# Attention of blocks 1 to 3 placed in new steps of a recurrence, and more zero matmuls between its steps

## The diff under test

- The pieces of attention of blocks 1 to 3 get new steps. In blocks 2 and 3 a unit of attention starts every six steps; its two pairs of row scores are three steps apart, and its column scores two steps apart.
- In blocks 2 and 3 row scores now use banks 2 and 3 and column scores banks 4 and 5; before, both used banks 2 to 5. Transposed keys go to bank 5, no longer bank 7.
- The splitting of rotated queries and keys into upper and lower float16 parts is cut: the keys at once, the queries in two halves, each with its own semaphores and step.
- The reciprocal norms of the attention rows are computed for tiles 0 to 2 and tile 3 apart.
- Most of the small head-norm operations on VectorE move from the end of a step to the gap before `h_hi`.
- The bias and the input products of the next eight steps are issued at steps of their own (`BIAS_AT`, `PIECES_AT`), no longer always behind steps 1, 5, 6 and 7 of eight.
- The zero matmuls of steps 0 to 95 go from 75 to 121: 20, 19 and 36 in the three stretches of 32 steps become 31, 44 and 46. Those of steps 96 to 126 stay at 96.

```diff
         QKV_W = {0: NQKV, 1: NQK, 2: NQK, 3: NQK}
-        KEY_BANKS = {0: 2, 1: 5, 2: 7, 3: 7}
+        KEY_BANKS = {0: 2, 1: 5, 2: 5, 3: 5}
         QT_BANKS = {0: (3, 5, 6, 7), 1: (6, 6, 7, 7), 2: (7, 7, 7, 7), 3: (7, 7, 7, 7)}
-        QT_HALF = {0: (0, 0, 0, 0), 1: (0, 1, 0, 1), 2: (1, 0, 0, 0), 3: (1, 0, 0, 0)}
-        ROW_BANKS = {0: (0, 1, 2, 3), 1: (2, 3, 4, 5), 2: (2, 3, 4, 5), 3: (2, 3, 4, 5)}
-        MQ_BANKS = {0: (7, 0, 5, 6), 1: (6, 7, 6, 7), 2: (7, 7, 7, 7), 3: (7, 7, 7, 7)}
-        COL_BANKS = {0: (1, 2, 3, 5), 1: (2, 3, 4, 5), 2: (2, 3, 4, 5), 3: (2, 3, 4, 5)}
+        QT_HALF = {0: (0, 0, 0, 0), 1: (0, 1, 0, 1), 2: (0, 0, 0, 0), 3: (0, 0, 0, 0)}
+        ROW_BANKS = {0: (0, 1, 2, 3), 1: (2, 3, 4, 5), 2: (2, 3, 2, 3), 3: (2, 3, 2, 3)}
+        MQ_BANKS = {0: (7, 0, 5, 6), 1: (7, 6, 7, 6), 2: (7, 7, 7, 7), 3: (7, 7, 7, 7)}
+        COL_BANKS = {0: (1, 2, 3, 5), 1: (2, 3, 4, 5), 2: (4, 5, 4, 5), 3: (4, 5, 4, 5)}
         PV_BANKS = {0: (6, 7, 0, 1), 1: (6, 7, 2, 3), 2: (6, 6, 6, 6), 3: (6, 6, 6, 6)}
         TURN_BANKS = {1: (6, 5, 6, 4), 2: (6, 6, 6, 6), 3: (6, 6, 6, 6)}
...
-        V_BANK = 7
+        V_BANK = 6
         SOON = 8
 
 
-        KEYS_AT = {1: 0, 2: 18, 3: 50}
-        KEYS_OUT_AT = {1: 1, 2: 20, 3: 52}
-        QT_AT = {1: (0, 0, 1, 1), 2: (18, 22, 28, 34), 3: (50, 54, 60, 66)}
-        QT_OUT_AT = {2: ((20, 21), (24, 25), (30, 31), (36, 37)), 3: ((52, 53), (56, 57), (62, 63), (68, 69))}
+        B2, B3 = (25, 31, 37, 43), (57, 63, 69, 75)
+        KEYS_AT = {1: 0, 2: 23, 3: 55}
+        KEYS_OUT_AT = {1: 1, 2: 24, 3: 56}
+        QT_AT = {1: (0, 0, 1, 1), 2: (22, 29, 35, 41), 3: (55, 61, 67, 73)}
+        QT_OUT_AT = {2: (("a23", "a25"), ("a30", "a31"), ("a36", "a37"), ("a42", "a43")),
+                     3: (("a56", "b57"), ("a62", "a63"), ("a68", "a69"), ("a74", "a75"))}
         QT_OUT_1 = {2: 2, 3: 3}
         QT_OUT_1_DVE = {0: 1, 1: 2}
-        ROWS_AT = {1: ((2, 3), (5, 7)), 2: ((21, 23), (27, 29), (33, 35), (39, 41)),
-                   3: ((53, 55), (59, 61), (65, 67), (71, 73))}
-        MAX_AT = {1: ((3, 4, 5, 6), (7, 8, 9, 10)), 2: tuple(tuple(b0 + 1 + g for g in range(KV)) for b0 in (21, 27, 33, 39)),
-                  3: tuple(tuple(b0 + 1 + g for g in range(KV)) for b0 in (53, 59, 65, 71))}
-        MQ_AT = {1: (7, 8, 11, 12), 2: (26, 32, 38, 44), 3: (58, 64, 70, 76)}
-        MQ_OUT_AT = {1: (8, 9, None, None), 2: (28, 34, 40, 46), 3: (60, 66, 72, 78)}
-        MQ_OUT_DVE = {1: (None, None, 12, 13)}
-        COLS_AT = {1: ((9, 10), (13, 14)), 2: ((29, 31), (35, 37), (41, 43), (46, 47)),
-                   3: ((61, 63), (67, 69), (73, 75), (78, 79))}
-        EXP_AT = {1: ((10, 11, 12, 13), (14, 15, 16, 17)), 2: ((30, 31, 32, 33), (36, 37, 38, 39), (42, 43, 44, 45), (47, 48, 49, 50)),
-                  3: ((62, 63, 64, 65), (68, 69, 70, 71), (74, 75, 76, 77), (79, 80, 81, 82))}
-        PV_AT = {1: ((14, 14), (17, 17)), 2: ((33, 34), (39, 40), (45, 46), (50, 51)), 3: ((65, 66), (71, 72), (77, 78), (82, 83))}
-        YT_AT = {1: (None, None, 19, None), 2: (35, 41, None, 52), 3: (67, 73, None, 84)}
-        YT_DVE_AT = {1: (15, 16, None, 19), 2: (None, None, 47, None), 3: (None, None, 79, None)}
-        TURN_AT = {1: (16, 17, 19, 20), 2: (36, 42, 48, 52), 3: (68, 74, 80, 84)}
-        NORM_AT = {1: (18, 20, 21, 22), 2: (38, 44, 50, 54), 3: (70, 76, 82, 86)}
-        Y_SQUARE_AT = {1: (19, 21, 22, 23), 2: (39, 45, 51, 55), 3: (71, 77, 83, 87)}
-        Y_SCALE_AT = {1: 24, 2: 56, 3: 88}
-        YN_AT = {1: 24, 2: 56, 3: 88}
-        YN_OUT_AT = {1: 25, 2: 57, 3: 89}
-        PROJ_AT = {1: 25, 2: 57, 3: 89}
-        X1_AT = {1: (26, 27), 2: (58, 59), 3: (90, 91)}
+        ROWS_AT = {1: ((2, 3), (5, 7)), 2: tuple((b0, b0 + 3) for b0 in B2), 3: tuple((b0, b0 + 3) for b0 in B3)}
+        MAX_AT = {1: ((3, 4, 5, 6), (7, 8, 9, 10)), 2: tuple((b0 + 1, b0 + 2, b0 + 4, b0 + 5) for b0 in B2),
+                  3: tuple((b0 + 1, b0 + 2, b0 + 4, b0 + 5) for b0 in B3)}
+        MQ_AT = {1: (7, 8, 11, 12), 2: tuple(b0 + 6 for b0 in B2), 3: tuple(b0 + 6 for b0 in B3)}
+        MQ_OUT_AT = {1: (8, 9, None, 14), 2: tuple(b0 + 7 for b0 in B2), 3: tuple(b0 + 7 for b0 in B3)}
+        MQ_OUT_DVE = {1: (None, None, 12, None)}
+        COLS_AT = {1: ((9, 11), (14, 16)), 2: tuple((b0 + 7, b0 + 9) for b0 in B2), 3: tuple((b0 + 7, b0 + 9) for b0 in B3)}
+        EXP_AT = {1: ((10, 11, 12, 13), (15, 16, 17, 18)), 2: tuple(tuple(b0 + 8 + g for g in range(KV)) for b0 in B2),
+                  3: tuple(tuple(b0 + 8 + g for g in range(KV)) for b0 in B3)}
+        PV_AT = {1: (15, 18), 2: tuple(b0 + 11 for b0 in B2), 3: tuple(b0 + 11 for b0 in B3)}
+        YT_AT = {1: (None, None, 19, 20), 2: tuple(b0 + 12 for b0 in B2), 3: tuple(b0 + 12 for b0 in B3)}
+        YT_DVE_AT = {1: (16, 17, None, None)}
+        TURN_AT = {1: (17, 19, 20, 21), 2: (39, 45, 51, 55), 3: (71, 77, 83, 87)}
+        NORM_AT = {1: (18, 20, 21, 23), 2: (40, 46, 52, 56), 3: (72, 78, 84, 88)}
+        Y_SQUARE_AT = {1: (19, 21, 22, 24), 2: (41, 47, 54, 57), 3: (73, 79, 85, 89)}
+        Y_SCALE_AT = {1: ("b23", "b25", "b25", "a26"), 2: ("b57", "a58", "b58", "b58"), 3: ("a87", "a88", "b88", "b90")}
+        YN_AT = {1: 26, 2: 58, 3: 90}
+        YN_OUT_AT = {1: 27, 2: 59, 3: 91}
+        PROJ_AT = {1: 27, 2: 59, 3: 91}
+        X1_AT = {1: (28, 31), 2: (60, 63), 3: (92, 93)}
         QKV_AT = {3: (21, 22)}
         QKV_OUT_AT = {3: (22, 23)}
         SQUARE_AT = 26
-        SUM_AT = 32
-        NORMS_AT = {2: tuple(n // 2 for n in range(QK_OPS)), 3: tuple(33 + n // 2 for n in range(QK_OPS))}
-        TRIG_A = {2: tuple(range(1, 9)), 3: (26, 27, 28, 29, 32, 33, 34, 35, 38, 39, 40, 41)}
-        TRIG_B = {2: (0, 4, 5, 6), 3: (27, 29)}
-        ADD_AT = {2: 11, 3: 45}
-        MUL_AT = {2: 14, 3: 46}
-        HI_AT = {2: (15, 16), 3: (47, 48)}
-        DUP_AT = {2: (17, 18), 3: (49, 50)}
-        LO_AT = {2: (17, 17), 3: (48, 49)}
+        SUM_AT = (34, 37)
+        NORMS_AT = {2: ("s0", "s0", "s0", "s1", "s2", "m3", "m4", "m5", "m6", "m7"), 3: tuple(f"m{38 + n}" for n in range(QK_OPS))}
+        TRIG_A = {2: tuple(range(1, 9)), 3: (28, 29, 32, 33, 34, 35, 38, 39)}
+        TRIG_B = {2: (0, 4, 5, 6), 3: (28, 29, 30, 31)}
+        ADD_AT = {2: (11, 13), 3: (43, 49)}
+        MUL_AT = {2: (14, 15), 3: (50, 51)}
+        HI_K_AT, HI_Q_AT = {2: 16, 3: 52}, {2: (15, 17), 3: (51, 58)}
+        DUP_K_AT, DUP_Q_AT = {2: 18, 3: 53}, {2: (20, 27), 3: (55, 59)}
+        LO_K_AT, LO_Q_AT = {2: 19, 3: 53}, {2: (19, 22), 3: (53, 66)}
         VALUES_AT = (3, 4, 5, 6)
         VALUES_OUT_AT = 7
+        HID_AT = (24, 24, 25, 55, 55, 66, 66, 69, 75, 81, 89, 96, 103, 111, 119, 127)
+        BIAS_AT = {1: 0, 2: 8, 3: 17, 4: 24, 5: 31, 6: 41, 7: 49, 8: 56, 9: 65, 10: 73, 11: 81, 12: 89}
+        PIECES_AT = {1: (1, 2, 3, 4), 2: (9, 10, 12, 13), 3: (19, 19, 20, 22), 4: (29, 29, 30, 30), 5: (32, 33, 35, 35),
+                     6: (41, 43, 44, 45), 7: (50, 50, 52, 53), 8: (61, 61, 62, 62), 9: (65, 67, 67, 70), 10: (75, 76, 77, 77),
+                     11: (82, 83, 84, 85), 12: (93, 93, 94, 94)}
+        for chunk in range(13, S // BANK_STEPS):
+            BIAS_AT[chunk] = BANK_STEPS * (chunk - 1)
+            PIECES_AT[chunk] = tuple(BANK_STEPS * (chunk - 1) + n for n in (4, 5, 6, 6))
         FMAX_AT, FROUND_AT, FCLIP_AT, FQ_AT, FQT_AT = 97, 101, 107, 110, 113
         LAST_SLOT = S - 1
 
         FILLER = (
-            0, 1, 1, 0, 0, 0, 0, 0, 0, 1, 1, 1, 0, 0, 0, 4, 0, 0, 1, 2, 0, 0, 0, 2, 0, 0, 1, 2, 1, 0, 1, 1,
-            0, 0, 0, 0, 0, 0, 0, 0, 0, 0, 2, 1, 0, 0, 0, 1, 0, 4, 0, 2, 0, 1, 0, 2, 0, 0, 1, 2, 1, 0, 1, 1,
-            0, 0, 0, 0, 0, 0, 0, 0, 0, 0, 2, 1, 0, 0, 0, 1, 0, 4, 2, 2, 0, 2, 1, 4, 0, 0, 4, 4, 2, 2, 1, 4,
+            0, 0, 2, 0, 1, 1, 2, 1, 1, 1, 2, 0, 0, 2, 2, 0, 2, 1, 0, 0, 0, 0, 0, 2, 3, 3, 1, 0, 3, 0, 1, 0,
+            2, 3, 1, 1, 0, 1, 3, 2, 1, 2, 0, 0, 2, 1, 1, 4, 0, 2, 0, 2, 2, 2, 0, 0, 3, 3, 1, 0, 3, 0, 1, 1,
+            3, 3, 1, 1, 0, 1, 1, 2, 1, 3, 0, 0, 1, 0, 1, 4, 0, 2, 1, 1, 1, 3, 0, 1, 3, 3, 1, 0, 3, 1, 1, 3,
             3, 4, 4, 4, 2, 2, 1, 4, 3, 4, 4, 4, 2, 2, 1, 4, 3, 1, 3, 4, 2, 2, 1, 4, 4, 4, 4, 4, 4, 4, 4,
...
+            def upper_q(k, h):
+                src, ts = turned_tiles(k, h, h + 1)
+                upper_free(k, h + 1)
+                A.activation(q_stack[:, k % 2, ts, :, :, 0:HD].rearrange("p t j g e -> p t (j g) e"), src[:, :, 0:HEADS, :],
+                             ACT.Copy).then_inc(hi_q, 1)
...
                 products_of(wh_hi, h_lo).then_inc(preact, 1)
-                chunk = t // BANK_STEPS + 1
+
+            def fill_next(t):
+                chunk = (t + 1) // BANK_STEPS + 1
                 if chunk < S // BANK_STEPS:
-                    if slot == 1:
-                        fill_bias(1 - dst)
-                    if slot == 5:
-                        pe.wait_ge(x1_ready, x1_needed(chunk))
-                    if slot in (5, 6):
```

(181 more changed lines are left out.)

29 lines of the change are left out of this document (12 added, 17 removed).

## What the kernel has to compute

```python
x = x + attn(cond(x, cond_1024), w_qkv, w_proj, q_gain)   # causal attention, 16 heads of 8, 4 KV heads, rotary
x = x + ffn(lstm(x, Wx, Wh, b), clips, w_gate, w_up, w_down)

def step(carry, xw_t):            # lstm, over the 128 positions, in order
    prev_h, prev_c = carry
    a = xw_t + prev_h @ Wh        # (16,128) @ (128,512)
    i, f, o = sigmoid(a[:, :H]), sigmoid(a[:, H:2*H]), sigmoid(a[:, 2*H:3*H])
    g = tanh(a[:, 3*H:])
    next_c = f * prev_c + i * g
    next_h = o * tanh(next_c)
    return (next_h, next_c), next_h
```

## Baseline

| what | value |
|---|---|
| median time | 337.89 us |
| span of the profiled execution | 333.5 us |
| time of the runs | 337.71, 337.89, 338.14 us |
| first and last gates tanh of the recurrence | 53.7 and 294.8 us from the span's start |
| TensorE matmul busy | 275.4 us, 83% of the span |
| VectorE busy | 229.1 us, 69% |
| ScalarE busy | 180.1 us, 54% |
| mean granted TensorE clock | 0.789 |
| gates tanh after waiting for the recurrence's matmuls | 66.3 us in 110 waits |

### Its profile

The page is one execution under the profiler, slowest core; times in us unless marked ns, Lnnn a source line. Parts: engine busy times, 40 slices in busy tenths (PEclk is TensorE's granted clock), DMA queues, the critical chain, the costliest instruction groups (busy, mean ns, idle before and its releaser), DMA issues.

```text
span 333.5 us, 9253 instructions
## 1 busy us (share of the span) xinstructions
PE 275.4 (83%) x3509; PEld 170.3 (51%) x3510; DVE 229.1 (69%) x1091; ACT 180.1 (54%) x560; POOL 45.1 (14%) x89
## 2 busy tenths in 40 slices
PE   6878798999989799999799999988788777849343
PEld 2445555866665577766566677554434444422100
DVE  4877966778788876765775766556575665567775
ACT  7547935655668766656535565434234232259580
POOL 6713320000010000000100000001000000006523
PEclk9999958796997855556955775599999999995755
DMA  4600000000000000000000000000000000000003
GB/s 112 176 3 3 3 0 2 3 2 2 4 4 2 0 3 2 3 3 2 2 0 3 2 3 3 2 0 2 3 0 2 1 3 2 0 3 0 0 0 126
DMA packets 3772, 4.04 MB, mean 12 GB/s; under 512 B 1168, under 2 KB 2448, under 8 KB 3728
## 3 DMA queue, kind: packets, MB, share of 16 engines
q1 hardware_dynamic: 3360, 3.28, 3.6%
q10 hardware_dynamic: 368, 0.16, 0.2%
HBM read 2.40 MB, written 1.05 MB: 10 GB/s over the span
## 4 chain that ended last, share of the span: by engine, by line
PE 46%; DVE 28%; ACT 16%; issue 6%; POOL 2%; DVEq 0%; ACTq 0%; POOLq 0%
PE bank L1327 15%; ACT tanh_c L947 5%; ACT gates_sb L942 4%; DVE prod L1840 4%; DVE h_hi L1848 4%; DVE gates_sb L1843 4%; PE bank L1148 4%; PE bank L1229 4%; PE bank L1391 4%; DVE neg_max L1624 2%; PE bank L1094 2%; PE bank L1103 2%; PE bank L1183 2%; PE bank L1057 2%; PE bank L1171 2%
## 5 line engine op out<-in xcount | busy, mean ns | idle before, releaser
L942 ACT ACTIVATE gates_sb<-bank 128x64 f32<-128x64 f32 x128 | 28.6, 224 | 68.4 <-PE bank L1327 66.3
L1327 PEld LDWEIGHTS bank<-h_hi,wh_hi 128*128 128x128 f16 x508 | 24.9, 103 | 72.7 <-DVE h_hi L1848 66.3
L1391 PE MATMUL bank<-ident_b,zero_w 128*128 128x512 bf16 x171 | 55.3, 420 | 0.0
L1327 PE MATMUL bank<-h_hi,wh_hi 128*128 128x16 f16 x508 | 34.2, 176 | 25.3 <-DVE h_hi L1848 24.3
L1840 DVE SCALAR_TENSOR_TENSOR prod<-gates_sb 128x32 f32<-128x32 f32 x128 | 24.6, 192 | 40.1 <-ACT gates_sb L942 37.5
L947 ACT ACTIVATE tanh_c<-gates_sb 128x16 f32<-128x16 f32 x128 | 27.6, 216 | 40.8 <-DVE gates_sb L1843 38.3
L1848 DVE TENSOR_TENSOR h_hi<-o_scaled,tanh_c 128x16 f16<-128x16 f32 x128 | 22.5, 176 | 25.1 <-ACT tanh_c L947 24.9
L743 ACT ACTIVATE probs<-bank,gain_max 128x512 f32<-128x512 f32 (+1 forms) x44 | 29.4, 677 | 6.7 <-PE bank L1103 6.1
L1327 PE MATMUL bank<-h_lo,wh_hi 128*128 128x16 f16 x508 | 32.7, 173 | 0.0
L1327 PE MATMUL bank<-h_hi,wh_lo 128*128 128x16 f16 x508 | 31.5, 171 | 0.0
L1229 PE MATMUL bank<-x1T,wx_sb 128*128 128x128 f32 x128 | 31.1, 357 | 0.0
(11 more groups left out here) (245 smaller groups left out, 500.1 us busy)
## 6 DMA issues: line engine op xcount, KB each, us to landing
xT_sb<-xT SPq DMA_DIRECT2D x4, 256.0 KB, 5.1
outT<-probs SPq DMA_DIRECT2D x4, 256.0 KB, 2.8
wh_sb<-Wh SPq DMA_DIRECT2D x1, 256.0 KB, 2.7
wx_sb<-Wx SPq DMA_DIRECT2D x1, 256.0 KB, 5.6
ffn_nat<-w_down SPq DMA_DIRECT2D x1, 176.0 KB, 4.0
ffn_nat<-w_gate SPq DMA_DIRECT2D x1, 128.0 KB, 4.4
ffn_nat<-w_up SPq DMA_DIRECT2D x1, 128.0 KB, 4.2
w_nat<-w_qkv ACTq DMA_DIRECT2D x1, 64.0 KB, 1.9
```

The costliest lines, as they stand in the source:

```text
L942: A.activation(gates_sb[:, now, 0:GATES * B], bank[(t // BANK_STEPS) % 2][:, slot:slot + GATES * B], ACT.Tanh, scale=scale).then_inc(gates ...
L1327: ins = E.matmul(bank[dst][:, col:col + B], w[:, g * P:(g + 1) * P], h[:, part, :], start=False, stop=True, skip_group_check=True)
L1391: E.matmul(bank[1 - ((t + 1) // BANK_STEPS) % 2][:, :], zero_w[:, :], ident_b[:, :].unsqueeze(1).broadcast_to([P, 4, P]), start=False, sto ...
```

## Measured

The edit saved 4.1% of the run time.

| | before | after |
|---|---|---|
| median time | 338.01 us (337.71 to 339.79, 4 runs) | 323.38 us (321.74 to 324.1, 4 runs) |
| span of the profiled execution | 333.5 us | 322.0 us |
| mean granted TensorE clock | 0.789 | 0.916 |
| first and last gates tanh | 53.7 and 294.8 us | 53.6 and 283.4 us |
| after the last gates tanh | 38.7 us | 38.6 us |

The ratio is 0.9591, with an interval of 0.9528 to 0.9655: 14.6 us less by the medians. The spans of the two profiled executions differ by 11.5 us. In the runs that list both, the time is 1.8 us over the span, so the profiled execution of the kernel before took about 335.3 us, 2.7 us under its median. Nearly all that the two traces differ by lies in the recurrence (241.1 us before, 229.8 us after), there in steps 0 to 95 (186.5 and 175.2 us), and of these in the 56 steps 32 to 87 (111.7 and 100.6 us).

The account below looks back on a forecast made before the run. Late steps run at the loop's own pace, middle ones are bound by TensorE at half speed. Gains of 6.5 us (6 clock, 0.5 waits) less 1.75 (0.75 norms, 1 crowding) gave about 4.7 us less: 333.2 us, range 327.5 to 341.0.

Parts of the forecast that it names:

- The bound on the gain: In some 56 slow steps of the recurrence, about 110 to 222 us, the full clock would save at most 12 us.
- its share: The change was expected to hold the clock in about half of the slow stretches of the recurrence: minus 6 us.
- Crowding at the full clock: In the recurrence's steps at the full clock, more zero matmuls crowd some steps: plus 1 us.
- waits of banks and semaphores: Bank and semaphore waits that fall away in the recurrence were worth about 0.5 us less.
- The norms in the gap: Some 15 norms moved into the gap before h_hi each add 0.05 us: plus 0.75 us.
- The way to the other side: Clock does not rise, a third of the 46 added zero matmuls lands on the path: plus 6.5 us; slower's chance 0.31.
- price of 0.42 us for a zero matmul: Time of one zero matmul on a TensorE without room, if the clock does not rise: about 0.42 us.

## Afterwards

### Why the prediction was wrong

**The main cause.** The kernel went from 338.01 to 323.38 us because TensorE's clock now holds while the attention of blocks 1 to 3 runs between the steps of the recurrence, and because the zero matmuls that hold it hardly ever delay a step. In steps 0 to 95 the clock stood at 0.50 (1.2 GHz) for 102.4 us before and for 22.3 us after. 36 steps that were at 0.50 before and at 1.00 after shortened from 2.053 to 1.765 us, 10.4 of the 11.3 us by which the recurrence of the two traces differs. Their attention work moved as well, but the clock alone makes nearly as much: 60 steps of the changed kernel that lost the full clock when its zero matmuls of steps 0 to 95 were left out went from 1.764 to 1.962 us, with less for TensorE to do. It takes both halves of the change, fitted to one another. With the new steps of attention and the old 75 zero matmuls the kernel took 342.2 us; with the old steps and the new 121 it took 352.9 us; with the new steps and no zero matmuls there, 334.2 us; with everything new but the zero matmuls one step late, 338.1 us; with everything new but most bias and input products at their old steps, 339.6 us. What the new banks are worth by themselves stays open, since no run separates them from the new steps.

**What the clock does here.** In the changed kernel TensorE had been busy for 5.00 of the 6.50 us ahead of a dip, with no wait for `h_hi` of over 0.8 us, and in the kernel before it fell at 114.5 us after 5.45 busy of 6.80 us, with waits of at most 0.5 us. So the clock falls without any long wait. But neither figure tells a stretch that falls from one that holds: late in the recurrence of the kernel before, TensorE was busy for 12.74 of 16 us, the same 80%, and waited 34 times for `h_hi` between 222 and 286 us, up to 0.6 us, at clock 1.00 throughout. What decides between the two stays open. The Trainium skill ("TensorE: Matmul & The Clock Gate", section "A second HAM failure mode: psum-queue depth-cycling") says of another kernel that "the PE micro-idles between MM groups frequently enough that HAM oscillates", HAM being the monitor that sets the clock; the trace agrees, in that the clock of the kernel before went up and down while TensorE never waited longer than 1.3 us for `h_hi`.

**The bound on the gain was right, its share was not.** The prediction said that TensorE at half speed bound some 56 slow steps and that the full clock would save at most 12 us there, and then expected the clock to hold in about half of them, minus 6 us. That half is the step that failed. It was a guess: no row said how even the new order of work would be. In the 56 steps 32 to 87, which make up that slow part, the clock was low for 85.3 us before and for 6.8 us after, and they took 111.7 and 100.6 us: 11.1 us less, nearly the whole bound. The medians differ by 14.6 us because the profiled execution of the kernel before lay 2.7 us under its median (its span of 333.5 us plus the 1.8 us between span and time); that part no step of the prediction could see.

**Crowding at the full clock was real but smaller.** The prediction added 1 us because more zero matmuls would crowd some steps even at full speed. With the new steps of attention, steps 5 to 7 ran at the full clock with 121, with 75 and with no zero matmuls; they took 6.18, 5.62 and 5.61 us, so there the new ones cost 0.56 us. Nearly all other full-clock steps run at the loop's own pace of 1.76 us, with up to four zero matmuls behind them. The prediction also took off 0.5 us for waits of banks and semaphores that fall away. The 36 steps that were at the full clock before and after became 0.75 us shorter together; how much of that such waits are is not shown.

**The norms in the gap cost nothing that can be measured.** The prediction added 0.75 us because each of some 15 small norm operations, moved into the gap ahead of `h_hi`, would delay it by 0.05 us. In the fifteen steps that have one, `h_hi` starts 0.939 us after the gates tanh, and 0.938 us with the norms back at the end of their step; the norm works while VectorE would wait for ScalarE's tanh of the cell. With them back the kernel took 322.7 us, within the spread of 323.4.

**The way to the other side was a real mechanism.** The prediction put it at 344.4 us: the clock doesn't rise, and the zero matmuls then stand in the path. Just this happened wherever attention and zero matmuls didn't fit (338 to 353 us), and worst with the new zero matmuls on the old steps, where they made up 11% of the chain that sets the end, against 4% in the kernels before and after. Its price of 0.42 us for a zero matmul was a mean over both clocks; the trace shows 0.61 us for one at 0.50, and three in 0.82 us at 1.00. The outcome could have gone either way: against none the 121 zero matmuls made the kernel with the new steps 11 us faster (323.4 and 334.2 us), and in place of the old 75 they made the one with the old steps 18 us slower (352.9 and 335.3 us on the same chip).

### What to carry to other kernels

Where a recurrence leaves TensorE short waits in every step, the clock is a resource of its own: list the steps by granted clock, and take the price of the low ones from the same steps of a trace in which they ran at the full clock, since means over different steps mislead. Zero matmuls are free only while the clock holds and they end before the next operand comes; at the low clock they lengthen the steps they stand in (in 41 steps at 0.50, 1.98 us without any and 2.22 us with the old table), so a table of them belongs to one schedule and has to be laid anew, step by step, when any TensorE work moves. Test such a pair of changes together before dropping it: here neither half alone brought a gain, and the new zero matmuls alone made the kernel clearly slower.

### What the runs showed that was not expected

- A half-way hold of the clock with zero matmuls can be worth less than nothing. On the new steps of attention the old 75 zero matmuls shortened the time at clock 0.50 in steps 0 to 95 from 149.9 us (with none) to 116.1 us, and the kernel took 342.2 us in place of 334.2.
- Moving the zero matmuls by one step cost 14.7 us (338.1 against 323.4, on two chips; the kernel before took 336.9 and 338.0 us on them). On the chip of the 338.1 us, the changed kernel with its norms at the end of their step took 322.7 us.
- Kernels whose clock holds repeat within 0.7 and 1.3% (321.74 to 324.1, 320.88 to 325.12 us); kernels whose clock goes up and down spread by up to 3 and 4% on one chip (331.0 to 341.5, 346.48 to 360.58), with the mean clock differing along with the time: 0.892 in the run of 331.0 us and 0.830 in that of 341.5. The kernel before stayed within 0.6% in four runs on one chip, but ranged from 332.21 to 340.39 us on another.
